# One item chunk of 64 in a group fetched row by row from SyncE and ScalarE, by byte offsets that VectorE scales

## The edit

In every group but the first, the last chunk of the last tile is no longer gathered by GpSimd. Its 128 rows are fetched into a buffer of its own, `gathered_x`, by single transfers: 44 from SyncE, in four parts of 11 between the user rows, and 84 from ScalarE, six in each of 14 rounds between its activations. SyncE loads the chunk's row numbers, VectorE multiplies them by 512, and the engines take byte offsets into a flat view of the table. The user rows are addressed in the same way, with their offsets scaled by VectorE in two halves. TensorE waits for the new transfers at that tile, and the transposition of the user rows and what hangs on it move one round later.

```diff
@@ -56,15 +57,23 @@
 LAG_SUM = 17
 LOGIT_DELAY = 2 * QT
 
-R_PT, R_PCOPY, R_PW, R_PX = 11, 11, 12, 13
-R_USER0, R_USER1 = 14, 4
+R_PT, R_PCOPY, R_PW, R_PX = 12, 12, 13, 14
+R_USER0, R_USER1 = 15, 4
 R_ONEHOT = 1
 R_OUT = 1
 
 H_MAX, H_SUB, H_EXPSUM, H_NORM, H_ATTN = 4, 5, 6, 7, 0
 
 USER_ROWS = 32
-USERS = 100000
+USERS, ITEMS = 100000, 100000
+ROW_BYTES = 4 * D
+R_HALF0, R_HALF1, R_XOFF = 8, 13, 15
+
+X_TILE, X_CHUNK = GT - 1, CPT - 1
+X_PHASE = 11
+X_SP = GQ * X_PHASE
+X_ACT = 6
+X_ROUNDS = (P - X_SP) // X_ACT
 
 FIRST = 3
 GATHER_SLOTS = 8
@@ -145,7 +154,11 @@
         onehot = sb("onehot", [P, 2, TILE], F32R)
         idx = sb("idx", [P, GQ, QT * CPT], I32)
         nidx = sb("nidx", [P, 1], I32)
-        nidx_row = sb("nidx_row", [1, P], I32)
+        gathered_x = sb("gathered_x", [P, D])
+        nidx_row, user_off = sb("nidx_row", [1, P], I32), sb("user_off", [1, P], I32)
+        xidx_row, x_off = sb("xidx_row", [1, P], I32), sb("x_off", [1, P], I32)
+        user_bytes = user_emb.bitcast(U8).rearrange("n d -> (n d)")
+        item_bytes = item_emb.bitcast(U8).rearrange("n d -> (n d)")
 
         user_rows = sb("user_rows", [P, D])
         user_T = sb("user_T", [P, GT, 2, NPT])
@@ -180,7 +193,9 @@
         s_idx = [sem(f"s_idx{k}") for k in range(GQ)]
         s_rate = sem("s_rate")
         s_nidx, s_user0 = sem("s_nidx"), sem("s_user0")
-        s_nidx_row = sem("s_nidx_row")
+        s_nidx_row, s_user_off = sem("s_nidx_row"), sem("s_user_off")
+        s_xidx_row, s_x_off = sem("s_xidx_row"), sem("s_x_off")
+        s_x_sp, s_x_act = sem("s_x_sp"), sem("s_x_act")
         s_user = [sem(f"s_user{k + 1}") for k in range(P // USER_ROWS)]
         s_t, s_l1, s_l2 = sem("s_t"), sem("s_l1"), sem("s_l2")
         s_a1, s_a2, s_bc = sem("s_a1"), sem("s_a2"), sem("s_bc")
@@ -218,6 +233,18 @@
         def softmax_live(g, r):
             return not isinstance(g, int) or 0 < softmaxes(g, r) <= TILES // HT
 
+        def has_x(g):
+
+            return not isinstance(g, int) or 0 < g < GROUPS
+
+        def load_offsets(engine, offsets, table_rows):
+            return nc.values_load_multi_w_load_instructions(
+                offsets, [engine], min_val=0, max_val=ROW_BYTES * (table_rows - 1),
+                skip_runtime_bounds_check_because="row numbers of the table, times a row's bytes")[1]
+
+        def row_at(table_bytes, offset):
+            return table_bytes[bass.ds(offset, ROW_BYTES)].rearrange("(a d) -> a d", a=1)
+
         def groups(eng, group, last_rounds):
             for g in range(FIRST):
                 group(g, GT)
@@ -245,15 +272,25 @@
                 sp.dma_start(nidx_row[:], node_idx[g].rearrange("p a -> a p")
                              ).then_inc(s_nidx_row, 16)
 
+            def load_xidx(g):
+                col = X_TILE % QT * CPT + X_CHUNK
+                with nc.allow_non_contiguous_dma(reason="row numbers of one chunk"):
+                    sp.dma_start(xidx_row[:], edge_idx[g, X_TILE // QT, :, col:col + 1]
+                                 .rearrange("p a -> a p")).then_inc(s_xidx_row, 16)
+
             def load_users(part):
                 at = USER_ROWS * part
-                picked = nc.values_load_multi_w_load_instructions(
-                    nidx_row[0:1, at:at + USER_ROWS], [mybir.EngineType.SP], min_val=0,
-                    max_val=USERS - 1,
-                    skip_runtime_bounds_check_because="node indices name rows of the table")[1]
-                for k, user in enumerate(picked):
-                    sp.dma_start(user_rows[at + k:at + k + 1, :], user_emb[bass.ds(user, 1), :]
-                                 ).then_inc(s_user[part], 16)
+                offsets = load_offsets(mybir.EngineType.SP, user_off[0:1, at:at + USER_ROWS], USERS)
+                for k, offset in enumerate(offsets):
+                    sp.dma_start(user_rows[at + k:at + k + 1, :].bitcast(U8),
+                                 row_at(user_bytes, offset)).then_inc(s_user[part], 16)
+
+            def load_items(part):
+                at = X_PHASE * part
+                offsets = load_offsets(mybir.EngineType.SP, x_off[0:1, at:at + X_PHASE], ITEMS)
+                for k, offset in enumerate(offsets):
+                    sp.dma_start(gathered_x[at + k:at + k + 1, :].bitcast(U8),
+                                 row_at(item_bytes, offset)).then_inc(s_x_sp, 16)
 
             sp.dma_start(nidx[:], node_idx[0]).then_inc(s_nidx, 16)
             sp.dma_start(idx[:, 0, :], edge_idx[0, 0]).then_inc(s_idx[0], 16)
@@ -278,45 +315,79 @@
                 load_idx(0, q)
             load_nidx(1)
             sp.wait_ge(s_ut, 1)
-            sp.wait_ge(s_nidx_row, 16)
+            sp.wait_ge(s_user_off, 1)
             load_users(0)
             load_users(1)
 
-            staged, listed, encoded = (sp.alloc_register("staged"), sp.alloc_register("listed"),
-                                       sp.alloc_register("encoded"))
+            staged, encoded = sp.alloc_register("staged"), sp.alloc_register("encoded")
+            halves, listed = sp.alloc_register("halves"), sp.alloc_register("listed")
             sp.reg_mov(staged, FIRST + 2)
-            sp.reg_mov(listed, (FIRST + 2) * 16)
             sp.reg_mov(encoded, FIRST * GQ + GQ)
+            sp.reg_mov(halves, 2 * (FIRST + 1))
+            sp.reg_mov(listed, FIRST)
 
             def wait_counted(semaphore, counted, g, value):
-                sp.wait_ge(semaphore, value if isinstance(g, int) else counted)
+                sp.wait_ge(semaphore, value(g) if isinstance(g, int) else counted)
+
+            def count(register, by, g):
+                if not isinstance(g, int):
+                    sp.reg_add(register, register, by)
 
             def group(g, _):
                 more = group_live(g, 0) and group_live(g, -1)
                 users_more = group_live(g, 0) and group_live(g, -2)
-                for q in range(GQ):
-                    if more:
-                        sp.wait_ge(s_t, done(g, QT * q + QT - 1, 0))
-                        load_idx(g + 1, q)
-                    if q == 0 and group_live(g, 2):
-                        sp.wait_ge(s_out_c, g - 1)
-                        sp.dma_start(out[g - 2], out_rows[:]).then_inc(s_out, 16)
-                    if q == 2 and more:
-                        wait_counted(s_ut, staged, g, isinstance(g, int) and g + 2)
-                        if users_more:
-                            wait_counted(s_nidx_row, listed, g, isinstance(g, int) and (g + 2) * 16)
-                        wait_counted(s_onehot, encoded, g, isinstance(g, int) and g * GQ + GQ)
-                        load_ratings(g + 1)
-                    if q >= 2 and users_more:
-                        load_users(q - 2)
-                    if q < 2 and more:
-                        load_users(q + 2)
-                    if q == 1 and users_more:
-                        load_nidx(g + 2)
-                if not isinstance(g, int):
-                    sp.reg_add(staged, staged, 1)
-                    sp.reg_add(listed, listed, 16)
-                    sp.reg_add(encoded, encoded, GQ)
+                if more:
+                    sp.wait_ge(s_t, done(g, QT - 1, 0))
+                    wait_counted(s_user_off, halves, g, lambda g: 2 * (g + 1))
+                    load_idx(g + 1, 0)
+                if group_live(g, 2):
+                    sp.wait_ge(s_out_c, g - 1)
+                    sp.dma_start(out[g - 2], out_rows[:]).then_inc(s_out, 16)
+                if users_more:
+                    load_nidx(g + 2)
+                    count(halves, 1, g)
+                if more:
+                    if not (isinstance(g, int) and g == 0):
+                        wait_counted(s_x_off, listed, g, lambda g: g)
+                    load_xidx(g + 1)
+                    count(listed, 1, g)
+                    load_users(2)
+                if has_x(g):
+                    load_items(1)
+
+                if more:
+                    sp.wait_ge(s_t, done(g, 2 * QT - 1, 0))
+                    load_idx(g + 1, 1)
+                    load_users(3)
+                if has_x(g):
+                    load_items(2)
+
+                if more:
+                    sp.wait_ge(s_t, done(g, 3 * QT - 1, 0))
+                    load_idx(g + 1, 2)
+                if has_x(g):
+                    load_items(3)
+                if more:
+                    wait_counted(s_ut, staged, g, lambda g: g + 2)
+                    if users_more:
+                        wait_counted(s_user_off, halves, g, lambda g: 2 * (g + 2) - 1)
+                    wait_counted(s_onehot, encoded, g, lambda g: g * GQ + GQ)
+                    load_ratings(g + 1)
+                    count(staged, 1, g)
+                    count(halves, 1, g)
+                    count(encoded, GQ, g)
+                if users_more:
+                    load_users(0)
+
+                if more:
+                    sp.wait_ge(s_t, done(g, 4 * QT - 1, 0))
```

(84 more changed lines are left out.)

## The program it belongs to

```python
e = item_emb[uv_adjacency]            # [4096, 64, 128]: 262,144 rows of 512 bytes, gathered
r = rating_emb[ratings]
p = user_emb[nodes]
x = relu(concatenate([e, r], axis=-1) @ w1 + b1)
x = relu(x @ w2 + b2)
pb = broadcast_to(p[:, None, :], x.shape)
a = relu(concatenate([x, pb], axis=-1) @ wa1 + ba1)
a = relu(a @ wa2 + ba2)
logits = (a @ wa3 + ba3)[..., 0]
attn = softmax(logits, axis=-1)
return einsum('nk,nkd->nd', attn, x)
```

## The kernel as it stood

| | |
|---|---|
| time, median of 3 | 2631.52 us (2627.93 to 2631.96) |
| the profiled execution | 2627.36 us, span 2625.6 us |
| TensorE busy | 2364.0 us, 90% |
| VectorE busy | 1979.2 us, 75% |
| GpSimd busy | 1952.7 us, 74% |
| ScalarE busy | 1652.2 us, 63% |
| software queue (GpSimd's) | 65568 packets, 134.41 MB |
| hardware queue (SyncE's) | 39646 packets, 18.43 MB |

### Its profile

One profiled execution on the slowest core, in us unless ns is written; L12 is line 12 of the kernel. 1 busy time (PEld: TensorE's weight loads), 2 busy tenths in 40 slices (PEclk: granted clock), 3 DMA queues, 4 the chain that ended last, 5 costly groups with the idle time before them and its releaser, 6 DMA issues.

```text
span 2625.6 us, 46803 instructions
## 1 busy us (share of the span) xinstructions
PE 2364.0 (90%) x10435; PEld 1564.4 (60%) x10435; DVE 1979.2 (75%) x3357; ACT 1652.2 (63%) x2722; POOL 1952.7 (74%) x2053
## 2 busy tenths in 40 slices
PE   5799999999899999999999999999999999999897
PEld 4476665666566666566565666566666656665564
DVE  4488777777777777777777777778778777777787
ACT  4476666666666666666666666666666666666663
POOL 7777777777777777777777777777777777777772
PEclk9899999999999999999999999999999999999998
DMA  3222222222222222222222222222222222222220
GB/s 95 60 59 61 60 55 60 60 59 59 58 57 60 60 59 60 55 60 61 58 61 57 57 61 60 59 61 55 60 60 60 60 57 58 60 59 60 60 53 20
DMA packets 105389, 154.41 MB, mean 59 GB/s; under 512 B 57895, under 2 KB 67182, under 8 KB 105086
## 3 DMA queue, kind: packets, MB, share of 16 engines
q0 software_dynamic: 65568, 134.41, 20.3%
q1 hardware_dynamic: 39646, 18.43, 3.7%
HBM read 150.58 MB, written 2.10 MB: 58 GB/s over the span
## 4 chain that ended last, share of the span: by engine, by line
POOL 67%; issue 23%; PE 6%; SPq 2%; DVE 1%; POOLq 1%; DMA 1%; ACT 0%; DVEq 0%
POOL gathered L328 67%; PE ps_l L586 2%; SPq L255 1%; PE ps_a L678 1%; PE ps_a L586 1%; PE ps_t L629 1%; POOLq L342 1%; PE ps_bc L696 1%; PE ps_lg L660 0%; DMA rating_rows<-in_rating_emb 0%; DVE weighted L496 0%; SPq L250 0%; PE ps_a L680 0%; SPq L269 0%; DMA gathered<-in_item_emb,idx 0%
## 5 line engine op out<-in xcount | busy, mean ns | idle before, releaser
L328 POOL DMA_INDIRECT gathered<-in_item_emb,idx x2048 | 1951.4, 953 | 624.8 <-issue 623.3
L490 DVE TENSOR_TENSOR e_lo<-ps_t,e_hi 128x512 fp32r<-128x512 f32 x512 | 352.7, 689 | 389.8 <-ACT e_hi L379 387.4
L678 PE MATMUL ps_a<-x,wa_f 128*128 128x512 f32 x1024 | 523.4, 592 | 0.6 <-DVE a_lo L522 0.6
L522 DVE SCALAR_TENSOR_TENSOR a_lo<-ps_a,a_hi 128x512 fp32r<-128x512 f32 x512 | 353.3, 690 | 220.6 <-ACT a_hi L394 218.3
L629 PE MATMUL ps_t<-cst,gathered 128*128 128x128 f32 x2048 | 326.8, 282 | 197.9 <-DMA gathered<-in_item_emb,idx 194.0
L390 ACT ACTIVATE x<-ps_l,b_col 128x512 f32<-128x512 f32 x512 | 351.5, 687 | 198.4 <-PE ps_l L586 166.7
L379 ACT ACTIVATE e_hi<-ps_t 128x512 fp32r<-128x512 f32 x512 | 307.3, 600 | 264.0 <-PE ps_t L629 264.0
L629 PEld LDWEIGHTS ps_t<-cst,gathered 128*128 128x128 f32 x2048 | 228.5, 141 | 358.5 <-issue 315.7
L394 ACT ACTIVATE a_hi<-ps_a 128x512 fp32r<-128x512 f32 x512 | 306.3, 598 | 190.3 <-PE ps_a L680 188.1
L680 PE MATMUL ps_a<-ind,user_st 128*128 128x512 f32 x512 | 406.4, 794 | 0.0
L386 ACT ACTIVATE x_hi<-ps_l 128x512 fp32r<-128x512 f32 x512 | 305.6, 597 | 148.5 <-PE ps_l L586 148.2
(11 more groups left out here) (65 smaller groups left out, 2872.9 us busy)
## 6 DMA issues: line engine op xcount, KB each, us to landing
user_rows<-in_user_emb SPq DMA_DIRECT2D x3968, 0.5 KB
gathered<-in_item_emb,idx POOLq DMA_INDIRECT x2048
rate_raw<-in_ratings SPq DMA_DIRECT2D x128, 80.0 KB
idx<-in_edge_idx SPq DMA_DIRECT2D x128, 8.0 KB
x<-in_node_of_edge SPq DMA_DIRECT2D x1, 2048.0 KB, 13.4
out_rows_dram<-out_rows SPq DMA_DIRECT2D x32, 64.0 KB
nidx_row<-in_node_idx SPq DMA_DIRECT2D x31, 0.5 KB
w_f<-in_w SPq DMA_DIRECT2D x1, 128.0 KB, 2.1
```

The costliest lines, as they stand in the source:

```text
L328: return nc.gpsimd.indirect_dma_start(out=dst, out_offset=None, in_=table, in_offset=bass.IndirectOffsetOnAxis(ap=index, axis=0))
L490: nc.vector.tensor_tensor(e_lo[:, r % 2, :], ps_t[:], e_hi[:, r % 2, :], ALU.subtract).then_inc(s_e_lo, 1)
L522: nc.vector.scalar_tensor_tensor(a1_lo[:, k, :], ps_a1[:], 0.0, a1_hi[:, k, :], ALU.max, ALU.subtract).then_inc(s_a1_lo, 1)
L678: nc.tensor.matmul(ps_a1[:], wa1_f[:, 0, :], x2[:, t, :], start=True, stop=False)
```

## On the chip

The edit cost 3.5% of the run time.

The changed kernel takes 2720.93 us (median of 4, 2719.59 to 2721.52), against 2629.8 us for the kernel before on the same chip: a ratio of 1.0347, with a 95% interval of 1.0333 to 1.0362. It is 3.5% slower. The profiled execution has a span of 2717.6 us.

A forecast was written before the change was run, and what follows sets the result against it. The prediction took GpSimd's gathers to bound the kernel: 2631.5 - 39.0 = 2592.5, plus about 4 us of late tiles, gives 2596 us, range 2587 to 2700.

The forecast's parts named there:

- GpSimd bounds the kernel before, and a gather less is 1.258 us less: GpSimd's chain of waits: one gather of 953 ns plus a 305 ns gap; 31 fewer take off 39.0 us.
- 4 us of late tiles: Added to the forecast time after the gathers' saving: about 4 us for tiles that come late.
- ScalarE's sequencer issues its six rows while its activations run, at the price of small waits: ScalarE, 14 of 16 tiles: six rows, 2.6 us, issued during activations, costing a few tenths of waits that slack takes.
- The byte offsets save at least 0.04 us a row: SyncE's row fetches: byte offsets leave out register work, perhaps two or three instructions of about 0.03 us.
- Loading a register costs 0.072 us, so 44 more cost 3.2 us, and the other issues of a group are 4 us: SyncE: 32 register loads take 2.30 us, 0.072 each; other issues of a group an estimated 4 us.
- SyncE or ScalarE as the bound would be the way to a slower kernel: SyncE at 83 us a group, 2709 us: SyncE at 83 us instead of 80.5 adds 78 us; ScalarE at 5.83 us a tile far more; slower 0.35.
- The sum of SyncE's group: SyncE: 172 rows at 0.479 us plus 4 us of other issues, 86.4 us against GpSimd's 79.2, before byte-offset savings.

## Review

### Why the prediction was wrong

The forecast was 2596 us, faster by the 39 us of 31 removed gathers; the kernel took 2720.93. The main cause is that SyncE became the bound: its list of issues takes 84.2 us a group of 16 tiles, without a wait in it, against 80.5 us that GpSimd's gathers set before the change and 79.2 that they would set after it. Of those 84.2, 8.9 us are four loads that bring 11 row offsets each into registers. With nothing altered but the size of those four parts (12, 12, 12 and 8 offsets, all 128 rows still fetched) the loads took 3.7 us and the kernel 2589.08 us. With the 44 rows of SyncE left out it took 2589.32 us, and with the 84 of ScalarE left out 2716.29.

- *GpSimd bounds the kernel before, and a gather less is 1.258 us less.* Right. Without the gather and without any fetch in its place the kernel took 2595.28 us, 33.9 us less than the 2629.15 before it. With all rows fetched and shorter register loads it gained 40.1, where 39.0 was reckoned. The 4 us of late tiles in the sum were a guess: that gain leaves no room for them, and in neither kernel does TensorE wait for the new rows.
- *ScalarE's sequencer issues its six rows while its activations run, at the price of small waits.* Right in what it does to the time: with ScalarE's 84 rows a group and none of SyncE's the kernel took 2589.32 us. The waits themselves are larger than the few tenths of a microsecond expected. In the changed kernel the activation of the first layer sits idle for 293.7 us with "issue" as the cause, a mean of 0.68 us for each of the 434 rounds that have rows; each such round also has a register load of 0.92 or 1.51 us. In the changed kernel's timeline an activation runs from 1301.73 for 0.60 us, and two rows are issued from 1301.81 to 1302.33, inside it. The Trainium skill, Perfetto Trace Analysis, Per-instruction lifecycle, has the sequencer of VectorE and ScalarE ready for the next instruction as soon as one is pushed into the engine's wait queue; the trace agrees in that overlap.
- *The byte offsets save at least 0.04 us a row.* Right, with room to spare: 32 user rows took 10.62 us in place of 13.03 to 13.4, which is 0.332 a row in place of 0.407, 0.075 saved and 12.9 us over 172 rows.
- *Loading a register costs 0.072 us, so 44 more cost 3.2 us, and the other issues of a group are 4 us.* This is the step that failed. The price per register was the time of a load of 32 divided by 32, and a load of 11 doesn't cost eleven of those: it cost 2.5 us in three parts of four and 1.35 in the other, 8.9 us in all. That is 5.7 us a group over the reckoning. The other issues were 4.4 us, near the estimate, but between the pieces stand another 6.0 us that the sum left out: 2.5 us behind the branch of the loop, and 3.5 us of register, semaphore and branch instructions and gaps. With both, 86.4 - 12.9 + 5.7 + 6.0 = 85.2 us, a microsecond over the measured 84.2 and on the wrong side of 79.2. Without either of the two terms the sum would be 79.5 or 79.2, level with GpSimd; the runs show this for the register loads alone. The missing 6.0 us could be read before the change: SyncE waited 184.1 of the 1500 us from 500 on, which is 9.9 us of a group of 80.4, so its list took 70.5 us, while 128 rows at 0.479 and 4 us of other issues make 65.3.
- *SyncE or ScalarE as the bound would be the way to a slower kernel: SyncE at 83 us a group, 2709 us.* That is what happened, by SyncE, at 84.2 us and 2720.93. It was given 0.35, yet its own 2709 us lay beyond the range's end of 2700. The sum of SyncE's group was 7 us over GpSimd's 79.2 before the saving, so terms that nobody had measured decided it: the saving in its favour, the register loads and the gaps against it. The slower pace holds for 26 of the intervals between output stores, and not for 31.

How the late SyncE shows: in the profile VectorE waits 315.2 us, in 31 waits, for the ratings that SyncE asks for after its rows, and GpSimd waits 143.9 us for slots; with the shorter loads the two waits are 41.7 and 6.4 us. TensorE stands still with them. In one such wait it starts no product between 1330.6 and 1342.1 us, and in the 16 us from 1332 it is busy 5.90 us; its granted clock there is 0.57 of full speed, that is mostly at the lower of its two levels, 1.2 GHz. The first 128x512 products after the wait take 0.63 us in place of 0.39. The mean clock of the span is 0.931, from 0.991 before. That fall follows the wait and doesn't cause the loss: SyncE waits for TensorE's tiles only twice, 10.0 us in all. And one execution of the kernel with the shorter loads had a mean clock of 0.904, lower still, and took 2588.28 us.

The traces show where the 128.0 us between the changed kernel's profiled execution (2717.6 us) and that of the kernel with shorter loads (2589.6) arise. From one output store to the next there are 31 intervals. In 26 of them, from the second to the 27th, the mean is 84.21 us against 79.33 (80.42 before the change), and 26 x 4.88 = 126.9. The first interval and the last four are about as long in both kernels: 80.5 and 80.7 us, 251.4 and 252.8.

### What to carry to other kernels

When work moves to an engine that only issues, add up that engine's whole list for one period, with the register loads and the gaps between as they stand in the timeline, and set it against the period of the bound. A table of busy time that doesn't count issuing doesn't show that list, but the trace before the change does: the period less the engine's waits, here 80.4 - 9.9 = 70.5 us. Less 9.6 us for the byte offsets of 128 rows, and with the 13.9 us of new issues and 8.9 of new register loads that the changed kernel's timeline has, that makes 83.7 us, where 84.2 were measured. If the sum comes out near the period, the size of each term matters more than the gain of the change. Cut register loads so that each starts at a multiple of 16 bytes of its row and holds a multiple of four offsets: here four such loads of 44 offsets in all cost 3.7 us and four others 8.9.

### What the runs showed of the hardware that wasn't expected

The time of a register load from a row in SBUF depends on where it starts and on its length in fours. Medians from the traces of the changed kernel and of the one with parts of 12, 12, 12 and 8 offsets, starts counted from the first byte of the offset row:

| offsets | start in bytes | us | engine |
|---|---|---|---|
| 11 | 44 and 88 | 2.54 | SyncE |
| 11 | 132 | 2.47 | SyncE |
| 11 | 0 | 1.35 | SyncE |
| 12 | 0 | 0.94 | SyncE |
| 12 | 48 and 96 | 1.01 | SyncE |
| 8 | 144 | 0.72 | SyncE |
| 32 | 0 to 384 in steps of 128 | 2.06 to 2.26 | SyncE |
| 6 | 176, 224, ... (multiples of 16) | 0.92 | ScalarE |
| 6 | 200, 248, ... (8 over one) | 1.51 | ScalarE |

ScalarE's loads alternate between the last two from one round to the next, with the same length and the same place in the round, so it is the start that counts. The rows fit one reading: a load that starts at a multiple of 16 bytes fetches its offsets four by four and those left over one by one, and a load that starts elsewhere fetches all of them one by one. An estimate from the table is 0.3 us and 0.2 us for each access: 8 offsets are 2 accesses, 0.3 + 0.4; 11 from byte 0 are 2 + 3, 0.3 + 1.0; 11 that start elsewhere are 11, 0.3 + 2.2; 6 are 3 or 6, 0.3 + 0.6 or 0.3 + 1.2. The 32 offsets, 8 accesses, come out low, at 1.9. The accesses themselves are inferred from these times.

The Trainium skill, Runtime: NRT & Kernel Launch, Instruction fetch mechanics, gives a register load as about 200 ns for each register, even in bulk; it speaks of loads from HBM, where the loads here read a row in SBUF. The loads of 11 that start off a multiple of 16 bytes come near that, with 2.54/11 = 0.23 us. The loads of 32 don't, with 2.08/32 = 0.065 us, and for them the measurement decides.

Behind the branch that closes a pass of SyncE's loop over the groups, the profile shows no instruction of SyncE for 2.4 to 2.7 us, in all 26 passes of the changed kernel that another one follows; before the change it was 2.4 to 2.8 us. SyncE waits for nothing that the profile shows, and what that time goes to stays open.
